# Reordering four pieces of work in a two-layer graph network kernel

### Which function is being tuned?

```python
h = relu(layernorm(x))                       # layer 0
K = 0.5 * (adj + adj^T) * sigmoid(U @ U.T)
d = rsqrt(max(K.sum(-1), 1e-12))
x = x + w_scale * (K * d[:, :, None] * d[:, None, :]) @ h
h = relu(layernorm(x)) @ W                   # layer 1
lh = leaky_relu(h, 0.2)
e = (lh @ a[:64])[:, :, None] + (lh @ a[64:])[:, None, :]
dj = 0.8 * adj + 0.2 * e
att = softmax(where(dj > 0, dj, -1e12), axis=1)
x = x + relu(att @ h)
```

### Which lines change?

Four orders change, and no instruction is added, dropped or resized.

1. VectorE's `degree` of a row moves from the beginning of the row event two later to the end of the event one later, after that event's `make_row`.
2. On ScalarE, at j = 1, the exponential of tile 0 comes before the row event instead of after the event's first half.
3. On VectorE, at the end of a step, `hidden_out` (x W rows to SBUF) of the next graph comes before `finish` of this one.
4. On TensorE the source rows are split: chunks 0 and 1 come at j = 15, before the row event and the gather of tile 13, and chunks 2 and 3 stay before the gather of tile 14. To make room in the order of the PSUM banks, row event 6 of graph b+2 moves from j = 15 to j = 14 on all engines.

```diff
-NEXT_AT = {10: [1, 2], 11: [3], 12: [4], 13: [5], 15: [6]}
+NEXT_AT = {10: [1, 2], 11: [3], 12: [4], 13: [5], 14: [6]}
 # VectorE, step
                     if j >= 2:
                         invert(b, j - 2)
-                    if rows and rows[0][1] >= 2:
-                        degree(rows[0][0], rows[0][1] - 2)
                     logits(b, j)
-                    for n, r in rows[1:]:
-                        if r >= 2:
-                            degree(n, r - 2)
                     shifts(b, j)
...
                     for n, r in rows:
                         if UNIT <= r < TILES:
                             make_row(n, r)
+                        if 1 <= r <= TILES:
+                            degree(n, r - 1)
...
-                finish(b)
                 if l0:
                     hidden_out(b + 1)
+                finish(b)
 # VectorE, before the main loop
             for r in range(1, TILES + 2):
-                if r >= 2:
-                    degree(0, r - 2)
...
+                if r <= TILES:
+                    degree(0, r - 1)
...
             hidden_out(0)
+            degree(1, 1)
             for r in range(3, EARLY_ROWS + 1):
                 make_row(1, r - 1)
-                degree(1, r - 2)
+                degree(1, r - 1)
 # ScalarE, step
+                    if j == 1:
+                        exponentials(b, 0)
                     if rows:
                         row_begin(*rows[0])
-                    exponentials(b, j - 1)
+                    if j > 1:
+                        exponentials(b, j - 1)
 # TensorE
-            def source_rows(b):
+            def source_rows(b, chunks):
                 pe.wait_ge(s_srcc, b + 1)
-                for q in range(4):
+                for q in chunks:
...
+                    if l0 and j == TILES - 1:
+                        source_rows(b + 1, (0, 1))
                     gather = (lambda: gather_row(b, j - 2)) if j >= 2 else None
...
                 if l0:
-                    source_rows(b + 1)
+                    source_rows(b + 1, (2, 3))
                 gather_row(b, TILES - 2)
...
-            source_rows(0)
+            source_rows(0, range(4))
```

### Where does the old version spend its time?

One profiled execution on the slowest core, in us unless ns is written; L12 is line 12 of the kernel. 1 busy time (PEld: TensorE's weight loads), 2 busy tenths in 40 slices (PEclk: granted clock), 3 DMA queues, 4 the chain that ended last, 5 costly groups with the idle time before them and its releaser, 6 DMA issues.

```text
span 1124.7 us, 13705 instructions
## 1 busy us (share of the span) xinstructions
PE 877.7 (78%) x4304; PEld 410.6 (37%) x4304; DVE 819.9 (73%) x1850; ACT 802.1 (71%) x1346; POOL 282.1 (25%) x213
## 2 busy tenths in 40 slices
PE   7797659786896779875897788977798868987565
PEld 3344424343343334432443333433343324442111
DVE  7854397689768877589776887599776896655664
ACT  5453139767796758966698677957597676988796
POOL 3421042123320342112420342202521232211001
PEclk9999679988999889989999889989899889998779
DMA  8754675789587784789677885769667786445563
GB/s 326 269 182 170 252 272 187 271 340 339 199 298 277 312 318 159 272 315 340 236 269 271 315 333 190 284 260 372 262 206 273 305 343 222 166 151 219 206 224 131
DMA packets 49785, 290.64 MB, mean 258 GB/s; under 512 B 5536, under 2 KB 7712, under 8 KB 23072
## 3 DMA queue, kind: packets, MB, share of 16 engines
q1 hardware_dynamic: 49712, 289.76, 68.9%
HBM read 285.54 MB, written 4.19 MB: 258 GB/s over the span
## 4 chain that ended last, share of the span: by engine, by line
PE 37%; DVE 21%; ACT 20%; issue 11%; DMA 8%; POOL 3%; SPq 0%; ACTq 0%; DVEq 0%
PE acc L956 11%; PE acc L857 10%; DVE k_rows L429 7%; ACT left L649 7%; DVE k_rows L438 6%; ACT adjt L728 6%; DMA pair<-adj_pairs 5%; ACT adjt L736 4%; PE work L835 3%; PE work L935 3%; DVE adjt L510 3%; DMA adjt<-adj_t 2%; POOL deg_inv L334 2%; PE work L912 2%; PE work L884 2%
## 5 line engine op out<-in xcount | busy, mean ns | idle before, releaser
L956 PE MATMUL acc<-adjt,weighed 128*64 128x512 f32 x1024 | 289.0, 691 | 113.7 <-ACT weighed L746 113.6
L334 POOL TENSOR_TENSOR deg_inv<-deg,minus_half 128x1 f32<-128x1 f32 x128 | 151.8, 1186 | 696.7 <-DVE deg L451 696.7
L728 ACT ACTIVATE adjt<-adjt,edge 128x2048 f32<-128x2048 f32 x128 | 255.8, 1998 | 11.3 <-DVE low_b L512 11.2
L736 ACT ACTIVATE adjt<-adjt,shift 128x2048 f32<-128x2048 f32 x128 | 255.6, 1997 | 0.2
L835 PE MATMUL work<-cst,k_rows 128*128 128x128 f32 x960 | 150.8, 291 | 60.6 <-DVE deg_part L438 42.2
L429 DVE TENSOR_TENSOR k_rows<-pair 128x1024 f32<-128x1024 f32 (+1 forms) x192 | 181.9, 970 | 20.5 <-DMA pair<-adj_pairs 16.2
L857 PE MATMUL acc<-left,scaled 128*64 128x512 f32 (+3 forms) x576 | 174.3, 567 | 24.5 <-ACT scaled L659 24.4
L857 PE MATMUL acc<-k_rows,scaled 128*64 128x512 f32 (+3 forms) x640 | 192.1, 593 | 1.0 <-ACT scaled L659 1.0
L510 DVE CUSTOM_DVE_ANT_0 adjt<-adjt,src_row 128x1024 f32<-128x1024 f32 x128 | 157.2, 1228 | 44.6 <-ACT exps L718 30.2
L438 DVE CUSTOM_DVE_ANT_0 k_rows<-k_rows,gate 128x1024 f32<-128x1024 f32 (+1 forms) x192 | 182.8, 977 | 2.2
L835 PEld LDWEIGHTS work<-cst,k_rows 128*128 128x128 f32 x960 | 108.0, 146 | 195.6 <-issue 112.9
(11 more groups left out here) (71 smaller groups left out, 741.0 us busy)
## 6 DMA issues: line engine op xcount, KB each, us to landing
adjt<-adj_t SPq DMA_DIRECT2D x128, 1024.0 KB, 4.8
pair<-adj_pairs SPq DMA_DIRECT2D x80, 1024.0 KB, 7.2
pair<-adj_pairs SPq DMA_DIRECT2D x16, 896.0 KB, 6.1
pair<-adj_pairs SPq DMA_DIRECT2D x16, 768.0 KB, 6.8
pair<-adj_pairs SPq DMA_DIRECT2D x16, 640.0 KB, 3.9
pair<-adj_pairs SPq DMA_DIRECT2D x16, 512.0 KB, 3.6
pair<-adj_pairs SPq DMA_DIRECT2D x16, 384.0 KB, 3.6
x_norm<-x_rows SPq DMA_DIRECT2D x8, 512.0 KB, 8.2
```

The source lines that it names most:

```text
L334: nc.gpsimd.tensor_tensor(deg_inv[:, r:r + 1], deg[:, r:r + 1], minus_half[:, :], ALU.pow).then_inc(s_deg, 1)
L728: nc.scalar.activation(a, a, ACT.Prelu, bias=edges_of[b % 2][:, j:j + 1], scale=-1.0, alpha=STEEP).then_inc(s_steep, 1)
L736: nc.scalar.activation(a, a, ACT.Exp, bias=shift[:, j:j + 1], accum_out=total_sum[:, j:j + 1]).then_inc(s_e, 1)
L956: m = pe.matmul(chunk_of(acc1, q), weighed[j % 2][:, :], adjt[j % ADJT_SLOTS][:, q * CHUNK:(q + 1) * CHUNK], start=(j == 0), stop=False)
```

### How long did it take before?

| | |
|---|---|
| time, median of 3 runs | 1125.76 us (1124.76 to 1131.43) |
| profiled execution: its own time, its span | 1126.47 us, 1124.7 us |
| mean granted TensorE clock, share of full | 0.904 |
| busy: TensorE, VectorE, ScalarE, GpSimd | 877.7, 819.9, 802.1, 282.1 us |
| DMA | 290.64 MB, mean 258 GB/s |
| chain that ended last, by engine | PE 37%, DVE 21%, ACT 20%, issue 11%, DMA 8%, POOL 3% |

### What was predicted before the run?

No engine was taken as full; the chain between engines at a step's turn bounds the kernel. Six turns at about 3.8 us (23 us) plus small degree waits give about 25 us, less 3 to 4 us: 1104 us, range 1091 to 1120.

### Faster or slower?

The edit saved 0.54% of the run time.

The changed kernel takes 1120.76 us (median of 8 runs, 1116.15 to 1124.61) against 1126.21 us before, a ratio of 0.9946 with a 95% interval of 0.9929 to 0.9964. That is 5.5 us of the 22 that were forecast. The profiled execution took 1122.42 us, its span is 1120.6 us and the mean granted TensorE clock 0.910.

The account below looks back on a forecast made before the run.

Parts of the forecast that it names:

- the 22 that were forecast: Whole kernel: about 25 us gained, some 3 to 4 us given back, for a predicted 1104 us.
- The path at the turn of a step: Turn of a step: first exponential (2.00 us) fills ScalarE's 6.20 us hole, x W rows (about 1.3 us) VectorE's 3.92 us wait.
- the second tile's Prelu: At each turn of a step, the second tile's Prelu was read as coming about 2.8 us earlier.
- Some 3.8 us at each of six turns: Turns with rows behind them: about 3.8 us gained at each of six, 23 us in all.
- Half of the source rows moves into an earlier hole of TensorE: Turn: half of 3.98 us of source rows moves earlier on TensorE; VectorE's 2.67 us wait shrinks by about 1 us.
- VectorE stalls at tile 10: Tile 10: VectorE would stall about 3 us for ScalarE's row 1 copy; mostly absorbed, otherwise time ends near 1132 us.
- Some 3 to 4 us are given back: Whole kernel: some 3 to 4 us of the gain lost to later waits for DMA and a busier TensorE.
- a shorter wait of ScalarE: Away from the turn: an earlier degree gives ScalarE some 0.5 us where VectorE leads; gain with turns about 25 us.

### Why the predicted 22 us came out as 5.5

**The main cause.** The forecast was 1104 us and the change gave 1120.76. The earlier degrees let GpSimd run its large SBUF products during VectorE's making of row 7, the last row of K that it makes in a step, at tile 15; and VectorE was held up by them just where it had become the last to be waited for. Some 16 us went that way. With GpSimd's products held back until row 7 was made, and everything else as changed, the kernel took 1103.33 us, 17.4 us less by the medians and 16.4 us by the ratios to the kernel before; with the same hold in the kernel before it took 1125.94 us, as without it. Held on both sides, the change is worth 22.6 us. That this is nearly the forecast 22 is in part luck: with the hold, steps 1 to 4 are 2.7 us shorter than before, not 3.8, and the rest comes from the first step and the last three.

How it looks. Before, at tile 15 of step 3 (timeline):

```profile
531.69 1.56 POOL L334 TENSOR_TENSOR deg_inv<-deg,minus_half 128x1 f32<-128x1 f32 x1 [12.84 <-DVE deg L451]
...
533.22 2.91 POOL L350 TENSOR_TENSOR ln_var<-ln_var,minus_half 128x16 f32<-128x16 f32 x1
...
534.42 1.42 DVE L429 TENSOR_TENSOR k_rows<-pair 128x1024 f32<-128x1024 f32 x2
...
535.75 1.22 DVE L438 CUSTOM_DVE_ANT_0 k_rows<-k_rows,gate 128x1024 f32<-128x1024 f32 x1
...
536.21 2.52 POOL L353 TENSOR_TENSOR x_norm<-x_norm,ln_var 128x1024 f32<-128x1024 f32 x1
...
536.90 1.98 DVE L438 CUSTOM_DVE_ANT_0 k_rows<-k_rows,gate 128x128 f32<-128x128 f32 x1
...
539.65 0.34 ACT L746 ACTIVATE weighed<-hidden,total_sum 128x64 f32<-128x64 f32 x1
...
540.98 1.94 PE L956 MATMUL acc<-adjt,weighed 128*64 128x512 f32 x8
```

and after:

```profile
531.30 2.92 POOL L350 TENSOR_TENSOR ln_var<-ln_var,minus_half 128x16 f32<-128x16 f32 x1 [9.68 <-DVE ln_var L463]
...
534.27 3.12 DVE L429 TENSOR_TENSOR k_rows<-pair 128x1024 f32<-128x1024 f32 x2
534.29 2.96 POOL L353 TENSOR_TENSOR x_norm<-x_norm,ln_var 128x1024 f32<-128x1024 f32 x1
...
537.21 1.94 POOL L367 TENSOR_TENSOR left<-hidden,flag 128x1024 f32<-128x1024 f32 x1
537.32 2.92 DVE L438 CUSTOM_DVE_ANT_0 k_rows<-k_rows,gate 128x1024 f32<-128x1024 f32 x1
539.23 3.86 POOL L372 TENSOR_TENSOR left<-left 128x512 f32<-128x512 f32 x4
...
540.17 1.34 DVE L438 CUSTOM_DVE_ANT_0 k_rows<-k_rows,gate 128x128 f32<-128x128 f32 x1
...
541.81 0.35 ACT L744 ACTIVATE weighed<-hidden,total_sum 128x64 f32<-128x64 f32 x1 [4.90 <-DVE total_sum L543]
...
542.21 3.68 PE L957 MATMUL acc<-adjt,weighed 128*64 128x512 f32 x8 [1.89 <-ACT weighed L744]
```

Before, GpSimd waited at this tile for a degree (L451, 12.84 us) and then took 1.56 us for its inverse root, so its normalising product (L353, for the graph three further on) began at 536.21, when VectorE had only part of row 7 left. After, the degree has long been there, GpSimd's queue runs 1.92 us ahead, and the product begins at 534.29, together with the row. The sums (L429) take 3.12 instead of 1.42 us, the next piece 2.92 instead of 1.22, and the row 7.17 instead of 4.39 us: 2.78 us in each of five steps, 13.9 us. Behind it ScalarE idles 4.90 us before it can weigh tile 14, where it had not idled; TensorE idles 1.89 us and runs that gather in 3.68 instead of 1.94 us. From the weighing of tile 15 to the finish the step then takes about 5.5 instead of 4.11 us, some 6.8 us more in five steps. The two can't simply be added up, since part of the longer row falls under other waits; what the trace of the kernel with the hold shows is 2.9 us less in each of steps 0 to 4 and 2.2 us less in step 5, some 16 us.

Point by point:

- *The path at the turn of a step runs through ScalarE's and VectorE's holes, which the first exponential and the x W rows fill.* Right. These two orders alone took the kernel to 1109.96 us, 14.7 us less and more than the whole change won, and steps 1 to 4 from 129.75 to 126.33 us each, finish to finish. Also in the whole change the second tile's Prelu came 2.8 us nearer to the finish, as said: it starts 7.2 us behind it (558.88 less 551.67) instead of 10.0 (558.60 less 548.62).
- *Some 3.8 us at each of six turns.* Nearly right where GpSimd does not interfere more than before, wrong in the others. Step 5 has no normalising product, since no graph is left three further on; its row 7 takes 5.46 us before and after, and the step went from 129.4 to 125.7 us. Steps 1 to 4, which have the product, went from 129.75 to 129.9 us.
- *Half of the source rows moves into an earlier hole of TensorE, so VectorE's 2.67 us wait for them shrinks by about 1 us.* It shrank to 1.52 us, but that was luck: with the earlier degrees alone and the source rows whole it was 1.52 us too (steps 0 to 4), as the longer row 7 brings VectorE there later, and with all four orders and GpSimd held it was 2.1 to 3.8 us in steps 0 to 5. The second half of the split rows waits 2.72 us for ScalarE's copy of the first (L936 at 536.57) and then takes 3.75 us, where the first half took 2.05. What the split is worth was not run alone; with GpSimd held, steps 1 to 4 took 127.0 us with all four orders and 126.3 us with only the first exponential and the x W rows moved and no hold, so in these steps the split and the degrees added nothing.
- *VectorE stalls at tile 10, where it now waits for ScalarE's copy of a row, but the DMA wait behind it mostly absorbs this.* Right. The stall came at 1.0 to 2.8 us a step, and with it taken away the kernel took 1119.44 us, the same within the measurement.
- *Some 3 to 4 us are given back, to later waits for DMA and a busier TensorE.* This is the step that failed. Some 16 us more were given back, and to GpSimd, which the sum did not hold at all: an earlier degree was counted as a shorter wait of ScalarE, and not as an earlier start of everything that stands behind it in GpSimd's queue. Its row was in the trace before: the last, 128-column piece of row 7 took 1.98 us under GpSimd's product, against 0.29 us where GpSimd was held back. With the earlier degrees alone row 7 took 6.99 us, but the kernel 1121.26 us, a little less than before: the longer row costs most only together with the other orders. Which of them lays it open was not run; the split of the source rows is the likely one, since whole source rows kept ScalarE busy until 2.02 us before it could weigh tile 14, against 4.90 us in the changed kernel.

The first finish came 2.6 us later than before in the changed kernel (291.45 against 288.84 us) and 2.5 us earlier with GpSimd held. In these traces the start-up has no part in the 2.6 us: VectorE's logits of tile 3 in the first step begin at 176.25 us, before at 176.09. From there to the finish the step takes 115.2 us in the changed kernel, 112.75 before and 112.3 with GpSimd held, so the loss is that of row 7 again.

### What carries over to other kernels?

An order that makes one engine's input ready earlier also starts that engine's next work earlier: read what stands behind the wait in its queue, and with what on other engines it will run at the same time. On VectorE and GpSimd look for pairs that both read two SBUF tensors, as the row and the product did here, and price the overlap from a pair that the trace already shows. A hold-up that is hidden costs nothing (holding GpSimd back in the kernel before left the time at a ratio of 0.9998) until another change takes away the wait that hid it; then a wait that keeps the off-path engine back can be worth more than the new order without it, here some 16 us against 5.5.

### What did the runs show of the hardware?

VectorE and GpSimd took turns rather than sharing the time. In the timeline of the changed kernel, VectorE's two sums run from 534.27 to 537.39 and GpSimd's product from 534.29 to 537.25, where the sums take 1.42 us and the product 1.90 us undisturbed: the times fit a product that stood until the first sum was through and a small second sum that stood until the product was (1.42 + 1.90 is 3.32 us, and the two together took 3.12). It hangs on where VectorE reads. The logits' second half (L512) has one input in PSUM: in the trace before it ran 3.84 us under GpSimd's subtraction of the mean (L345) and took no longer (0.01 us over all), while the making of rows, with both inputs in SBUF, lost 8.6 us in some 11 us under that same line. The Trainium skill, page "SBUF — State Buffer", section "Who interferes with whom", states it so: a VectorE instruction with two SBUF inputs contends with a GpSimd instruction that reads SBUF, and one with at most one SBUF input, outside the modes in which it uses two ports, does not. The traces agree, with the numbers above. The section "SBUF: two separate sides" of the same page of the Trainium skill says that the one that starts first has the shared ports for its whole instruction. The sums and the product above fit that; GpSimd's powers do not bear it out here. In the trace of the changed kernel the 128x16 power of L361 (2.93 us or more) ran 11.3 us under VectorE's L438, which also has both inputs in SBUF and lost 0.06 us.

TensorE's clock fell in the changed kernel where TensorE had become idle. The stretch of the late gather of tile 14 in the changed kernel, and that of the same gather before (us, busy us of PE, PEld, DVE, ACT and POOL with counts, granted clock, DMA share, GB/s):

```profile
542.20:545.90 3.70, 3.69 (x9) 0.85 (x9) 2.58 (x7) 2.93 (x4) 1.28 (x3) 0.50 0.11 45
```

```profile
540.90:543.00 2.10, 2.10 (x11) 0.64 (x10) 1.17 (x3) 1.92 (x2) 2.02 (x2) 1.00 0.99 412
```

The granted clock was 0.50, the 1.2 GHz level, after idle times of 2.72 and 1.89 us on TensorE, and 1.00, the 2.4 GHz level, before, where the engine had no idle time ahead of this gather. The eight matmuls took 3.68 instead of 1.94 us: the wait for VectorE was paid a second time there. In steps 0 to 4 of the changed kernel this gather took 2.66, 2.70, 3.68, 3.50 and 3.44 us behind idle times of 1.9 to 3.6 us, and in step 5, behind 1.9 us, it took 1.94 us at 1.00; so an idle time of that length went with the lower level in most steps, not in all. In the kernel before it took 1.94 us in every one of these steps. The lower level is seen without the wait for VectorE too: with GpSimd held, where no idle time stands ahead of this gather, it took 1.94 us in three of these steps and 2.51 to 3.13 us in the others, behind the second half of the source rows, which waits for ScalarE's copy of the first.
